# Other load order, other task orders on every engine, and tasks moved between the engines of a layer kernel

### What does this kernel compute?

```python
x = x + attn(layernorm(x))      # causal, 16 heads of 8, D = 128, 2048 tokens, rotary Q and K
x = x + ffn(layernorm(x))
# attn
scores = einsum('bhsd,bhtd->bhst', Q, K) / sqrt(8);  scores[causal] = -inf
out = einsum('bhst,bhtd->bhsd', softmax(scores), V).reshape(B, S, D);  return out @ W_O.T
# ffn: 32 experts of width 128, the best 4 of each token, and a shared one of width 512
topk_scores, topk_idx = top_k(softmax(flat @ router_w.T + router_bias), 4)   # normalised to sum 1
out = sum over the 4 of topk_score * (silu(x @ gate_e) * (x @ up_e)) @ down_e
out = out + silu(flat @ sgate_w.T) * (flat @ sup_w.T) @ sdown_w.T
```

### What was edited?

- The first load is now xT of chunk 1, then the first part of `one` (weights and query tables), then `xq` (it was on ACT's queue), then xT of chunk 0, the first part of `two` (rotary tables of the keys), and only then chunks 2, 3 and 4. PE does dev:1 ahead of center, and the ten filling matmuls ahead of dev:1 are gone.
- The expert weights are loaded in groups of 4, 1, 1, 2, 1: four before the first round trip of the maxima, none after the first, one after the second, none after the third, then 1, 2, 1.
- The ones column of V's tile is set in POOL's prologue (it stood after scale:1).
- The low parts of chunks 1 and 2 (lo:1, lo:2) go from POOL to DVE, the query turns rows:0,0 and rows:0,2 and one turn of attention (aT:1) from ACT to DVE, x2l from DVE to POOL, half of the expert tiles hT from DVE to ACT. The 16 weight copies of each token half are dealt out anew (DVE, POOL: 6, 10 to 5, 11 in half 0; ACT, DVE, POOL: 6, 6, 4 to 5, 2, 9 in half 1).
- All four task orders and the bank numbers are written anew. The amount of matmul work is the same but for the ten fillers. Waits on a count now follow the engine that has the task, and some waits for "everything read" become waits for "written".

```diff
 NPROB = 16
 RING = 7
 WARM = 12
-SPIN = {("dev", 1): 10, ("K", 0): 2}
+SPIN = {("K", 0): 2}
 STATED = 1
 OVER_XT = NPROB - 1 - (OWN + S - 1) // (HG * P)
 ROUTE = 14
 FIXED = 4
 OVER = HALF
 COVER = 7
-SUM_DVE = 3
 NLOAD = 9
-FIRST_LOADS = 4
+LOADS = (4, 0, 1, 0, 1, 2, 1, 0, 0)
 XL = NX // NLOAD
 WSIZE = 3 * D
 LAST_KEYS = [START[NG + 1 + ((b + 1) * WSIZE - 1) // S] - 1 for b in range(OVER)]
-COPY_ON = (["dve"] * 6 + ["pool"] * 10, ["act"] * 6 + ["dve"] * 6 + ["pool"] * 4)
-SIDE = dict(x2T=("act", "act"), rpT=("dve", "act"), wT=("dve", "act"), overw=("dve", "act"), gather=("dve", "act"), turned=("dve", "act"),
-            Y=("dve", "act"))
 
 
 PE_ORDER = """
-center@6 dev:1@0 K:0@6 dev:2@1 K:1@2 K:2@0 dev:3@1 V:1@6 rows:0,0@2 rows:0,1@1 rows:0,2@3 rows:0,3@4 dev:4@5 rows:1,0@4 rows:1,1@0 rows:1,2@1
-rows:1,3@2 max:0@3 max:1@4 rows:2,0@0 max:2@1 rows:2,1@2 max:3@0 max:4@3 max:5@4 max:6@1 max:7@0 max:8@6 K:3@3 V:2@4 max:9@1 K:4@2 V:3@5 max:10@4
...
+rows:1,2@2 K:3@3 max:2@0 rows:1,3@1 rows:2,0@6 V:1@2 max:3@6 max:4@4 rows:2,1@0 max:5@1 max:6@6 rows:2,2@5 V:2@4 max:7@1 max:8@6 max:9@0 V:3@2
+max:10@1 rows:2,3@3 max:11@6 max:12@4 K:4@0 V:4@1 max:13@6 max:14@5 scores:0@4 scores:1@2 max:15@6 scores:2@1 max:16@3 scores:3@5 max:17@4 scores:4@6
+rows:3,0@2 scores:5@1 scores:6@3 scores:7@5 av:0 scores:8@6 max:18@1 scores:9@2 max:19@3 scores:10@4 scores:11@5 max:20@6 max:21@1 scores:12@2
...
 ACT_ORDER = """
-center dev:1 dev:2 hi:0 dev:3 hi:1 rows:0,0 rows:0,1 rows:0,2 rows:0,3 hi:2 rows:1,0 rows:1,1 rows:1,2 rows:1,3 rows:2,0 V:1 dev:4 rows:2,1 V:2 V:3
-rows:2,2 hi:3 rows:2,3 exp:0 exp:1 exp:2 exp:3 exp:4 exp:5 exp:6 V:4 exp:7 rows:3,0 rows:3,1 exp:8 exp:9 exp:10 hi:4 sums:0 exp:11 exp:12 exp:13
...
+V:3 V:4 exp:0 exp:1 exp:2 exp:3 rows:3,0 exp:4 exp:5 exp:6 exp:7 exp:8 exp:9 exp:10 exp:11 exp:12 exp:13 exp:14 hi:4 rows:3,1 rows:3,2 exp:15 rows:3,3
+exp:16 sums:0 exp:17 rows:4,0 exp:18 exp:19 sums:1 exp:20 exp:21 exp:22 exp:23 exp:24 exp:25 exp:26 exp:27 sums:2 rows:4,1 exp:28 exp:29 exp:30 exp:31
+rows:4,2 sums:3 exp:32 exp:33 exp:34 exp:35 aT:0 exp:36 exp:37 exp:38 exp:39 rows:4,3 exp:40 exp:41 exp:42 x2T:0 exp:43 exp:44 exp:45 exp:46 exp:47
...
 DVE_ORDER = """
-stats:0 var:1 rope:0 sum:0 var:2 rope:1 sum:1 rope:2 sum:2 max:0 var:3 max:1 max:2 max:3 max:4 max:5 whole:0,0 max:6 whole:0,1 var:4 whole:0,2 mt:0
-rope:3 max:7 max:8 max:9 max:10 max:11 whole:1,0 whole:1,1 whole:1,2 mt:1 max:12 max:13 max:14 max:15 rope:4 max:16 max:17 max:18 whole:2,0 max:19
...
+stats:0 var:1 rope:0 sum:0 rope:1 sum:1 var:2 rows:0,0 rows:0,2 lo:1 rope:2 sum:2 var:3 max:0 max:1 lo:2 max:2 rope:3 max:3 max:4 max:5 max:6
+whole:0,0 var:4 whole:0,1 whole:0,2 max:7 mt:0 max:8 max:9 max:10 max:11 whole:1,0 whole:1,1 max:12 whole:1,2 mt:1 max:13 max:14 max:15 max:16 max:17
+rope:4 whole:2,0 whole:2,1 whole:2,2 max:18 mt:2 max:19 max:20 max:21 max:22 max:23 max:24 max:25 max:26 whole:3,0 max:27 whole:3,1 max:28 whole:3,2
...
 POOL_ORDER = """
-pad rstd:0 scale:0 rstd:1 scale:1 zero rstd:2 scale:2 lo:0 lo:1 queries:0 lo:2 queries:1 queries:2 rstd:3 scale:3 rstd:4 sum:3 lo:3 scale:4 causal:0
...
+rstd:0 scale:0 rstd:1 pad scale:1 lo:0 rstd:2 scale:2 queries:0 rstd:3 scale:3 queries:1 queries:2 sum:3 rstd:4 scale:4 lo:3 causal:0 causal:1
+causal:2 causal:3 queries:3 causal:4 causal:5 sum:4 causal:6 causal:7 causal:8 queries:4 causal:9 causal:10 causal:11 causal:12 causal:13 lo:4
...
+x2l:0 causal:56 causal:57 causal:58 causal:59 causal:60 causal:61 causal:62 causal:63 copy:0,0 causal:72 copy:0,1 causal:73 causal:74 copy:0,2
...
@@ -207,6 +205,11 @@
 ORDER = {}
 ORDER["pe"], BANK = order_of(PE_ORDER)
 ORDER["act"], ORDER["dve"], ORDER["pool"] = (order_of(t)[0] for t in (ACT_ORDER, DVE_ORDER, POOL_ORDER))
+
+
+EITHER = ("copy", "sum", "lo", "x2l")
+ON = {task: engine for engine in ORDER for task in ORDER[engine] if task[0] in EITHER}
+COPY_ON = [[ON["copy", a, b] for b in range(OVER)] for a in range(NA)]
 
@@ -438,9 +441,17 @@
             w = TILES[n] * P
             return roped[:, n % 2, 0:w], t1[:, 0:w], t2[:, 0:w]
 
-        def summed(engine, n):
-
-            engine.wait_ge(s["sum_dve"] if n < SUM_DVE else s["sum_pool"], n + 1 - SUM_DVE * (n >= SUM_DVE))
+        def made(engine, kind, n):
+
+            on = ON[kind, n]
+            engine.wait_ge(s[f"{kind}_{on}"], sum(ON[kind, m] == on for m in range(n + 1)))
+
+        def low_part(n):
+
+            w = TILES[n]
+            at = 1 if n == 0 else 2
+            b = pre(n).rearrange("p t h r -> p (t h) r")
+            return b[:, :, at * DK:(at + 1) * DK], roped[:, n % 2, 0:w * P].rearrange("p (th d) -> p th d", d=DK), b[:, :, 0:DK].bitcast(F32)
 
@@ -466,22 +477,21 @@
                 sp.dma_start(qbd[3 * DK:2 * ROWS:ROWS, f % QBUF].bitcast(F32),
                              maxima[f % 2].rearrange("(h c) i -> c h i", h=HG)[0:2 * BPA].rearrange("(k t) h i -> k t h i", k=2)).then_inc(m_in_s[f % 2], 16)
 
+            load_turned(1)
             sp.dma_start(one[:, 0:O_WO], one_in[:, 0:O_WO]).then_inc(s["w_in"], 16)
-            load_turned(1)
+            sp.dma_start(xq[:], xq_in).then_inc(s["xq_in"], 16)
             load_turned(0)
-            load_turned(2)
             sp.dma_start(two[:, 0:T_MASK], two_in[:, 0:T_MASK]).then_inc(s["tab_in"], 16)
-            for n in range(3, NCH):
+            for n in range(2, NCH):
                 load_turned(n)
             sp.dma_start(two[:, T_MASK:], two_in[:, T_MASK:]).then_inc(s["two_in"], 16)
             sp.dma_start(one[:, O_WO:], one_in[:, O_WO:]).then_inc(s["wo_in"], 16)
             sp.dma_start(three[:], three_in).then_inc(s["three_in"], 16)
-            for k in range(FIRST_LOADS):
-                load_experts(k)
-            for f in range(len(PHASES)):
-                max_to_queries(f)
-                if FIRST_LOADS + f < NLOAD:
-                    load_experts(FIRST_LOADS + f)
+            for f, n in enumerate(LOADS):
+                if f:
+                    max_to_queries(f - 1)
+                for k in range(sum(LOADS[:f]), sum(LOADS[:f]) + n):
+                    load_experts(k)
             taken(sp, "part", PAIRS - 1)
             sp.dma_start(out[:, 0], yacc[:, 0]).then_inc(s["o_st"], 16)
             sp.wait_ge(s["yo_dve"], 1)
@@ -508,6 +518,8 @@
             pool.memset(prek[:, :, :, :, 3 * DK:3 * DK + 2].rearrange("p b t h r -> p (b t h) r").bitcast(F32), 1.0)\
                 .then_inc(s["mem_pool"], 1)
 
+            pool.memset(vext[:, :, :, DK:DK + 1], 1.0).then_inc(s["zero_pool"], 1)
+
             def rstd_of(t0, w):
                 pool.tensor_tensor(rstd[:, t0:t0 + w], veps[:, t0:t0 + w], mhalf[:, 0:w], ALU.pow).then_inc(s["rstd_pool"], 1)
 
@@ -529,21 +541,13 @@
                 pool.wait_ge(s["mem_pool"], 5)
@@ -556,7 +560,7 @@
             def rope_sum(n):
                 taken(pool, "K", n)
                 if n >= 2:
-                    pool.wait_ge(s["lo_pool"], n - 1)
+                    made(pool, "lo", n - 2)
                 pool.tensor_tensor(*halves_of_rope(n), ALU.add).then_inc(s["sum_pool"], 1)
 
             def causal(u):
@@ -717,6 +725,12 @@
                 else:
                     act.activation(sg[:, part_of(a, h)], gates, ACT.Tanh, scale=0.5).then_inc(s["tanh_act"], 1)
 
+            def evacuate_hidden(a, h):
+                written(act, "hT", a, h)
+                if PAIRS * a + h >= 2:
+                    written(act, "down", *two_before(a, h))
+                act.activation(hT[:, part_of(a, h)], bank("hT", a, h)[:, 0:2 * P], ACT.Copy).then_inc(read_sem("hT", a, h), 1)
+
             def evacuate_down(a, h):
                 written(act, "down", a, h)
                 if PAIRS * a + h >= 2:
                 {"center": evacuate_centred, "V": evacuate_v, "dev": squares, "hi": high, "rows": evacuate_rows, "exp": exps, "sums": sums,
                  "aT": attention_turned, "x2T": x2_turned, "x2h": x2_high, "route": route, "rpT": places_turned, "wT": weights_turned,
@@ -1050,7 +1063,7 @@
                 written(dve, "K", n)
                 dve.wait_ge(s["scale_pool"], n + 1)
                 if n:
-                    summed(dve, n - 1)
+                    made(dve, "sum", n - 1)
                 src = bank("K", n)[:, 0:w * P].rearrange("p (t h d) -> p t h d", t=w, h=NH)
                 o1 = t1[:, 0:w * P].rearrange("p (t h d) -> p t h d", t=w, h=NH)
                 o2 = t2[:, 0:w * P].rearrange("p (t h d) -> p t h d", t=w, h=NH)
@@ -1064,8 +1077,13 @@
             def rope_sum(n):
                 taken(dve, "K", n)
                 if n >= 2:
-                    dve.wait_ge(s["lo_pool"], n - 1)
+                    made(dve, "lo", n - 2)
                 dve.tensor_tensor(*halves_of_rope(n), ALU.add).then_inc(s["sum_dve"], 1)
+
+            def low(n):
+
+                dve.wait_ge(s["hi_act"], n + 1)
+                dve.tensor_tensor(*low_part(n), ALU.subtract).then_inc(s["lo_dve"], 1)
 
             def max_step(q):
@@ -1313,6 +1331,15 @@
```

(101 more changed lines are left out.)

25 lines of the change are left out of this document (5 added, 20 removed).

### What did one profiled run look like?

The page is one execution under the profiler, slowest core; times in us unless marked ns, Lnnn a source line. Parts: engine busy times, 40 slices in busy tenths (PEclk is TensorE's granted clock), DMA queues, the critical chain, the costliest instruction groups (busy, mean ns, idle before and its releaser), DMA issues.

```text
span 134.5 us, 4718 instructions; the slowest of 8 cores (132.1 to 134.5 us)
## 1 busy us (share of the span) xinstructions
PE 127.5 (95%) x1734; PEld 103.0 (77%) x1734; DVE 103.2 (77%) x325; ACT 81.4 (61%) x223; POOL 56.2 (42%) x125
## 2 busy tenths in 40 slices
...
GB/s 110 178 241 316 309 333 112 7 214 32 229 13 234 46 204 136 104 12 2 2 5 6 0 5 0 10 1 7 0 5 5 0 0 5 2 5 0 20 7 20
DMA packets 4614, 9.87 MB, mean 73 GB/s; under 512 B 1776, under 2 KB 2800, under 8 KB 4592
## 3 DMA queue, kind: packets, MB, share of 16 engines
...
## 4 chain that ended last, share of the span: by engine, by line
PE 82%; DMA 5%; POOL 5%; DVE 3%; issue 2%; ACT 1%; POOLq 0%; DVEq 0%
PE ring L738 55%; PE acc L738 14%; PE ring L748 4%; DMA maxima<-mturned 4%; PE ring L793 3%; PE ring L933 2%; POOL prek L544 2%; PE ring L977 2%; DMA qbd<-maxima 2%; POOL qbd L554 1%; ACT square L620 1%; POOL rstd L512 1%; DVE pmax L1085 1%; PE ring L845 1%; DVE hot L1161 1%
## 5 line engine op out<-in xcount | busy, mean ns | idle before, releaser
L647 ACT ACTIVATE prob<-ring 128x512 f32<-128x512 f32 (+3 forms) x96 | 39.3, 481 | 13.9 <-PE ring L738 13.4
L1085 DVE TENSOR_REDUCE pmax<-ring 128x1 f32<-128x512 f32 x48 | 31.6, 681 | 1.8 <-PE ring L738 1.6
L738 PE MATMUL ring<-qbd,kst 128*128 128x512 f32 (+2 forms) x96 | 29.6, 377 | 1.3 <-DMA qbd<-maxima 1.3
L738 PE MATMUL ring<-kst,qbd 128*128 128x512 f32 (+1 forms) x80 | 27.8, 401 | 0.4 <-issue 0.2
L566 POOL TENSOR_SCALAR_AFFINE_SELECT prob<-prob 128x64 f32<-128x64 f32 x64 | 15.8, 257 | 26.0 <-ACT prob L647 24.6
L738 PEld LDWEIGHTS ring<-qbd,kst 128*128 128x128 f32 x96 | 16.5, 189 | 4.9 <-DMA qbd<-maxima 1.7
L1082 DVE CUSTOM_DVE_ANT_0 masked<-ring,two 128x256 f32<-128x256 f32 (+1 forms) x32 | 17.4, 547 | 2.2 <-PE ring L738 2.1
L738 PEld LDWEIGHTS acc<-prob,vext 128*9 128x9 f32 x768 | 15.5, 91 | 3.2 <-issue 2.3
L738 PE MATMUL acc<-prob,vext 128*9 128x128 f32 (+7 forms) x768 | 17.9, 242 | 0.0
L738 PEld LDWEIGHTS ring<-kst,qbd 128*128 128x128 f32 x80 | 14.1, 188 | 4.3 <-issue 0.8
L594 POOL COPY loose_w<-ew 128x384 f32 x14 | 7.4, 552 | 11.8 <-PE ring L738 11.8
...
## 6 DMA issues: line engine op xcount, KB each, us to landing
...
```

Source lines behind the costliest of these rows:

```text
L647: act.activation(prob[:, u % NPROB, :, col0(u):], scores[:, :, col0(u):], ACT.Exp, scale=SCALE).then_inc(read_sem("scores", u), 1)
L738: return nc.tensor.matmul(o, a, b, start=start, stop=stop, skip_group_check=True)
L1085: dve.tensor_reduce(found, bank("max", q)[:, 0:w], AX, ALU.max).then_inc(read_sem("max", q), 1)
```

### How long did it take before?

| | busy us | share of span |
|---|---|---|
| PE matmul | 127.5 | 95% |
| PE weight load | 103.0 | 77% |
| DVE | 103.2 | 77% |
| ACT | 81.4 | 61% |
| POOL | 56.2 | 42% |

### What happened to the run time?

Slower: a run takes 2.7% more time than it did.

The changed kernel took 139.49 us (median of 4, 139.36 to 141.1), the kernel before 136.17 us beside it: ratio 1.0274, interval 1.0197 to 1.0351. Single executions of a kernel, of the one before too (138.48 us, one of 13), are over 1.5% longer than its fastest; they count in the medians and not in the ratios. The profiled execution took 139.46 us; the span of its slowest core, core 3, is 137.8 us. The experiments ran on chips on which the kernel before took 136.4 to 136.5 us, so they are compared by ratio.

A forecast was written before the change was run, and what follows sets the result against it. PE was taken as almost gapless from about 21 us on, so only an earlier start, its few gaps or the tail could win: 136.06 - 1.6 - 0.4 - 0.2 + 0.3 = 134.2 us, range 132.4 to 136.2 us.

The forecast's parts named there:

- The front: Start of the kernel: chunk 1 loaded first and two low parts moved from POOL to DVE, counted as 1.6 us earlier.
- the wait for the returned maxima: Gap of 1.32 us behind the front: earlier DVE and fewer expert loads beside the round trip may save 0.4 us.
- The new dealing of tiles at the tail: Tail of the kernel: dealing the tiles out anew was counted as a gain of 0.2 us.
- 0.3 us were to go back: DVE, almost full from 20 us on, gets two low parts and two query turns: a loss of 0.3 us.
- The way to the other side: Late chunk 2 and weights cancel the front's win, full DVE delays maxima: about 137.5 us; slower by over 0.3% had 0.19.

### Why was the prediction wrong?

The forecast was 134.2 us, faster; the kernel took 139.49 us, 3.7 us slower than before. The reason is one wait at the tail that the prediction had not looked for, and the clock that it brought down.

The main cause: in token half 1 ACT has the weight copies 1, 3, 5, 12 and 14. To learn the experts' numbers it reads the whole range from 1 to 14 into registers, one instruction of 3.23 us on an engine that works through its list in order (six numbers from 0 took 0.94 us before). Behind it stand two copies, and only then the turned weights for which PE has nothing else to do: PE waits 2.96 to 3.00 us on all eight cores. Behind the wait the granted clock is 0.50 (the 1.2 GHz level), on the slowest core for some 5.5 us of PE work. With the reads cut to five and ACT's small tiles put ahead of four of its five copies, all other lists untouched, the kernel took 0.9911 of the time before. With the wait kept but filled with 28 dummy matmuls it took 1.0064, and in its profiled execution the clock stayed at 1.00 on all eight cores. So, in shares of 136.2 us: the change without the gap -1.2 us, the wait +2.1 us (1.0064 - 0.9911, with what ACT's other order does besides), the clock +2.9 us (1.0274 - 1.0064), together +3.7 us: the three are differences of one chain, so that they add up is no proof of its own. The three ratios have intervals of 0.3 to 0.8% on either side, so each part is good to about half a microsecond, the clock's to 1 us. Longer reads alone are not enough: fourteen numbers read by ACT in the kernel before (1.42 us instead of 0.94) left its time as it was, 1.0005, as PE has 4.1 us of other work there. Whether PE's old order in this place would have closed the gap by itself was not tried.

The Trainium skill has the clock in "TensorE: Matmul & The Clock Gate", Part 1: the engine's default state is the throttled one, "and activity releases the throttle", with 1.2 and 2.4 GHz as the two levels. The traces agree: 1.00 up to the wait, 0.50 behind it, and 1.00 throughout when dummies kept PE active in the wait.

Point by point:

- The front was to come 1.6 us earlier, as chunk 1 is loaded first and two low parts (lo:1 and lo:2, the fine halves of the keys) leave POOL for DVE: right, in size too. dev:1 began at 4.22 instead of 6.97 us by the median core, and the first tile of the attention scores at 27.07 instead of 28.67: 1.6 us, or about 2.0 with one tile more done by then. (The first maximum came 2.4 us earlier, but part of that is only that three tiles were moved behind it.) How much of it is the loads' and how much the low parts' was not tried apart.
- 0.4 us of the wait for the returned maxima was to be saved: wrong. PE's wait for them between 20 and 100 us grew, from a mean of 0.6 us per core (1.3 at most) to 1.0 us (2.4 at most), and all of PE's idle time there from 0.8 to 1.6 us. The five other traces with the new lists have 1.5 to 1.9 us, the other one with the old lists has 0.6 us, so this is no chance of one execution. It differs from core to core, and the slowest counts. In one trace (fourteen dummies in the tail's gap, core 1) the clock also fell to 0.50 behind such a wait, of 1.65 us. That is where part of the front's gain went: with the tail's gap closed the median core's span was 2.0 us shorter than before, but the time only 1.2 us. Whether the new groups of weight loads or the earlier start makes these waits was not tried.
- The new dealing of tiles at the tail was to be worth 0.2 us: this step failed, and with it the forecast. I counted busy time moved between engines and never asked what each engine does before a tile that PE needs next. What the runs showed in its place: the tail cost 5.0 us (2.1 for the wait and 2.9 for the clock). Ahead of that PE has another new wait, 0.67 us for a tile of DVE (x2n), which was still there when the gap was closed.
- 0.3 us were to go back since DVE is full: hardly seen. A low part was 0.69 us on DVE (1.28 us on POOL), and DVE's busy time as a whole fell from 103.2 to 98.6 us on the slowest core. But on two of eight cores PE waits 0.7 us for a maximum of DVE in the middle, which no core of the kernel before does.
- A term that the sum did not have: with the gap closed PE's real work, the same matmuls, took 2.2 us less per core than before (119.9 against 122.1 us), while PE idled 2.3 us more. Without this the front's gain would have been used up by the waits, so that kernel's -1.2 us is not the forecast sum come true. No run shows what makes it.
- The way to the other side that was named (late chunk 2, full DVE, 137.5 us) had the right side and the wrong place. Little of it happened: PE waited for tokens behind the first chunk on two of eight cores, 0.28 and 0.54 us.
